# Flags of every second pair written as fp8 by VectorE, and layer 1's first two blocks in another order

**Profiler page.** One profiled execution on the slowest core, in us unless ns is written; L12 is line 12 of the kernel. 1 busy time (PEld: TensorE's weight loads), 2 busy tenths in 40 slices (PEclk: granted clock), 3 DMA queues, 4 the chain that ended last, 5 costly groups with the idle time before them and its releaser, 6 DMA issues.

```text
span 1584.9 us, 42248 instructions
## 1 busy us (share of the span) xinstructions
PE 1340.7 (85%) x18313; PEld 724.7 (46%) x18576; DVE 1036.5 (65%) x1665; ACT 1144.0 (72%) x1109; POOL 357.6 (23%) x593
## 2 busy tenths in 40 slices
PE   6579769788988988898889899898958958989896
PEld 3233323334433433333343344333323338989896
DVE  7866878767887786778778877877735362322233
ACT  0689879889999999999999999999959920000000
POOL 1211332322232332323232423322112110000000
PEclk9799989999999999999999999999989978989998
DMA  7977999999999999999999999999947694978780
GB/s 194 191 137 137 235 179 203 161 214 158 207 174 216 185 178 219 173 214 164 220 171 211 174 219 180 183 211 170 197 75 138 127 191 156 387 264 299 245 298 22
DMA packets 135333, 304.17 MB, mean 192 GB/s; under 512 B 31953, under 2 KB 32017, under 8 KB 135017
## 3 DMA queue, kind: packets, MB, share of 16 engines
q0 software_dynamic: 79824, 219.58, 74.8%
q1 hardware_dynamic: 53017, 77.62, 15.2%
q10 hardware_dynamic: 2304, 4.20, 0.7%
HBM read 386.88 MB, written 66.91 MB: 286 GB/s over the span
## 4 chain that ended last, share of the span: by engine, by line
issue 32%; ACT 26%; PE 24%; DMA 9%; DVE 7%; POOL 1%; SPq 0%; POOLq 0%; DVEq 0%; ACTq 0%
ACT prob L794 18%; PE ps L981 16%; ACT ps L785 6%; PE ps L969 5%; DMA edges<-edge 3%; DMA edge<-adj_t 3%; DVE best L526 2%; DMA off<-rowst 2%; PE ps L1045 1%; DVE off L511 1%; DVE ps L533 1%; ACT rowst L810 1%; PE ps L987 1%; DMA ent<-ent_t 1%; POOL off L397 0%
## 5 line engine op out<-in xcount | busy, mean ns | idle before, releaser
L794 ACT ACTIVATE prob<-ps,t_lo 125x1024 f32<-125x1024 f32 x528 | 580.7, 1100 | 75.5 <-PE ps L969 74.8
L981 PE MATMUL ps<-prob,ent 125*32 125x256 f32 x8448 | 573.0, 389 | 14.7 <-ACT denT L803 14.7
L785 ACT ACTIVATE ps<-s_bc,t_hi 125x1024 f32<-125x1024 f32 x500 | 558.8, 1118 | 15.8
L969 PE MATMUL ps<-off,negrow 128*128 128x512 bf16 x793 | 264.2, 388 | 145.7 <-DVE ps L533 38.4
L981 PEld LDWEIGHTS ps<-prob,ent 125*32 125x32 f32 x8448 | 222.2, 110 | 337.7 <-issue 187.5
L981 PE MATMUL ps<-prob,ones 125*32 125x256 f32 x4224 | 328.8, 383 | 1.9 <-issue 1.9
L526 DVE TENSOR_TENSOR best<-best,off 125x2048 bf16<-125x2048 bf16 x264 | 321.3, 1217 | 1.1
L1045 PE MATMUL ps<-adjb,off 125*128 125x129 f16 x4224 | 251.4, 224 | 36.1 <-DVE ps L729 18.4
L511 DVE TENSOR_SCALAR off<-adjb,code 125x1024 bf16<-125x1024 bf16 x528 | 238.4, 492 | 49.8 <-PE ps L969 45.1
L1045 PEld LDWEIGHTS ps<-adjb,off 125*128 125x128 fp8e4 x4224 | 250.1, 100 | 37.4 <-issue 30.2
L408 POOL DMA_DIRECT2D edges<-edge x214 | 123.5, 577 | 603.7 <-DVE edge L521 594.3
(11 more groups left out here) (122 smaller groups left out, 472.3 us busy)
## 6 DMA issues: line engine op xcount, KB each, us to landing
adjb<-adj_t POOLq DMA_DIRECT2D x264, 512.0 KB, 15.7
edges<-edge POOLq DMA_DIRECT2D x231, 256.0 KB, 13.8
off<-edges SPq DMA_DIRECT2D x77, 768.0 KB, 5.3
edge<-adj_t POOLq DMA_DIRECT2D x33, 512.0 KB, 8.6
s_bc<-s_row SPq DMA_DIRECT2D x8, 512.0 KB, 7.9
ent<-ent_t SPq DMA_DIRECT2D x1, 2112.0 KB, 8.4
x_d<-x SPq DMA_DIRECT2D x8, 260.0 KB, 19.8
xs<-x_t SPq DMA_DIRECT2D x8, 256.0 KB, 12.0
```

The lines of the kernel that those rows point to most:

```text
L785: A.activation(score[g % 2][0:J], s_bc[0:J, b % 2, :], ACT.Relu, bias=t_hi[0:J, jt:jt + 1]).then_inc(relu_in, 1)
L794: A.activation(prob[0:J, g % PROBS, :], score[g % 2][0:J], ACT.Exp, bias=t_lo[0:J, jt:jt + 1]).then_inc(prob_in, 1)
L969: ins = M(score[g % 2][:, h * HALF:(h + 1) * HALF], negrow[:, :], off[:, at + h * HALF:at + (h + 1) * HALF], start=False, stop=True, skip_ ...
L981: ins = M(ps[r * COL:(r + 1) * COL, 4 + k // 2, k % 2 * QUART:(k % 2 + 1) * QUART], side, pr[:, r * QUART:(r + 1) * QUART], start=fresh an ...
```

**Old kernel.**

| what | value |
|---|---|
| median of 3 runs | 1589.49 us (1588.6 to 1595.56) |
| profiled execution, its time and its span | 1586.72 us, 1584.9 us |
| busy over the span: TensorE, ScalarE, VectorE, GpSimd | 85%, 72%, 65%, 23% |
| stretch from 700 to 1140 us (440 us of the sweep): busy ScalarE, TensorE, VectorE | 426.97, 395.52, 345.31 us |
| same stretch: mean granted TensorE clock, DMA busy share | 1.00, 1.03 |
| stretch from 1190 to 1230 us: busy ScalarE, VectorE; DMA share | 37.77, 20.13 us; 0.75 |
| stretch from 1340 to 1585 us (layer 1): busy TensorE; DMA share | 219.38 us; 0.74 |
| stores of flags, as issued | 231 of 256 KB, median 13.8 us from issue to landing |

**Computes.**

```python
# layer 0
scores = (Wh @ a1)[:, None] + (We @ a2)[None, :]      # 8192 x 8192
e = jnp.where(scores > 0, scores, 0.2 * scores)
e = jnp.where(adj > 0, e, NEG_BIG)
h = softmax(e, axis=1) @ entity_embs + item_embs
x = layernorm(x + elu(h))
# layer 1
a = (adj == 1).astype(x.dtype)
x1 = a @ x / jnp.sum(a, axis=1, keepdims=True)
x = layernorm(x + concatenate([x1, x], axis=1) @ weight + bias)
```

**Modification.** Every pair with an odd number, beside pairs 33 to 49, has its flags written as fp8 and stored without a cast. Leaky parts that VectorE would take after its last pair go back to ScalarE: those of tile 26 of the last unit but one, and of tiles 3 and 26 of the last. In layer 1, TensorE takes groups 0 to 8 of block 0, then groups 0 to 8 of block 1, then groups 9 and 10 of block 0 and of block 1; block 1's groups 9 and 10 get two buffers of their own. SyncE's queue issues block 1's loads before the store of the last block's x, which so comes after block 0's first nine groups. The diff, cut to its core:

```diff
+LATE = 2
+SOON = GROUPS - LATE

 def plain(q):
-    return BP <= q < BP + 17
+    return BP <= q < BP + 17 or q % 2 == 1

-VECTOR = {first_pair(u) * PAIR + t for u in range(U) if UNITS[u][0] for t in BY_VECTOR}
+VECTOR = {first_pair(u) * PAIR + t for u in range(U) for t in BY_VECTOR
+          if UNITS[u][0] and first_pair(u) + t // PAIR + LEAD < TOTAL}
...
-                 for v in range(GROUPS)]
+                 for v in range(GROUPS + LATE)]
...
-        def edge_load(sp, b, v):
-            sp.dma_start(edge2[v].bitcast(I16).rearrange("p (k n) -> p k n", k=GROUP),
+        def edge_load(sp, b, v, at=None):
+            at = v if at is None else at
+            sp.dma_start(edge2[at].bitcast(I16).rearrange("p (k n) -> p k n", k=GROUP),
...
             for b in range(BLOCKS):
                 if b == BLOCKS - 1:
+                    for k in range(ESLOTS):
+                        sp.wait_ge(edge_st[k], stores_of(k))
+                    sp.wait_ge(score_in, TOTAL * PAIR)
+                    for v in range(LATE):
+                        edge_load(sp, 1, SOON + v, GROUPS + v)
+                    for v in range(SOON):
+                        sp.wait_ge(e2_used, v + 1)
+                        edge_load(sp, 1, v)
                     store_x1(b)
...
-            for k in range(ESLOTS):
-                sp.wait_ge(edge_st[k], stores_of(k))
-            with sp.Fori(1, BLOCKS) as b:
+            with sp.Fori(2, BLOCKS) as b:
...
             for r in range(BP):
-                if r < LEAD:
-                    relus_behind(TOTAL + r)
                 v, k = divmod(r, GROUP)
...
-                dve.wait_ge(e2_used, (b + 1) * GROUPS)
+                dve.wait_ge(e2_used, 2 * SOON + LATE if first else (b + 1) * GROUPS)
...
+            pe.wait_ge(agg_free, 1)
+            for v in range(SOON):
+                pe.wait_ge(e2_made, GROUP * (v + 1))
+                rows_loaded(v)
+                neighbours(0, v, v)
+                if v == 4:
+                    turn_x1(BLOCKS - 1)
+                if v == 5:
+                    weigh_x1(BLOCKS - 1)
+            pe.wait_ge(agg_free, 2)
+            for v in range(SOON):
+                pe.wait_ge(e2_ld[v], 16)
+                neighbours(1, v, v)
+            for v in range(SOON, GROUPS):
+                pe.wait_ge(e2_made, GROUP * (v + 1))
+                rows_loaded(v)
+                neighbours(0, v, v)
+            for v in range(SOON, GROUPS):
+                pe.wait_ge(e2_ld[v + LATE], 16)
+                neighbours(1, v, v + LATE)
...
-            edges_of(0, 0, {5: lambda: turn_x1(BLOCKS - 1), 6: lambda: weigh_x1(BLOCKS - 1)}, True)
             with pe.Fori(0, BLOCKS // 2 - 1) as two:
-                edges_of(two * 2 + 1, 1, {})
-                edges_of(two * 2 + 2, 0, {})
-            edges_of(BLOCKS - 1, 1, {})
+                edges_of(two * 2 + 2, 0)
+                edges_of(two * 2 + 3, 1)
```

More of the change, by code:

```diff
@@ L239, in gnn_program @@
         x1_st = sem("x1_st")
-        e2_ld = [sem(f"e2_ld{v}") for v in range(GROUPS)]
+        e2_ld = [sem(f"e2_ld{v}") for v in range(GROUPS + LATE)]
         x2_clear = sem("x2_clear")
@@ L293, in stores_of @@
             return 16 * len(range(k, TOTAL - BP, ESLOTS))
-        def edge_load(sp, b, v):
-            sp.dma_start(edge2[v].bitcast(I16).rearrange("p (k n) -> p k n", k=GROUP),
+        def edge_load(sp, b, v, at=None):
+            at = v if at is None else at
+            sp.dma_start(edge2[at].bitcast(I16).rearrange("p (k n) -> p k n", k=GROUP),
                          edges[bass.ds(b * BP + v * GROUP, GROUP)]
-                         .rearrange("k p n -> p k n")).then_inc(e2_ld[v], 16)
+                         .rearrange("k p n -> p k n")).then_inc(e2_ld[at], 16)
         @block.sync
@@ L1029, in _, with neighbours @@
             turn_sums(U - 1)
-            def edges_of(b, n, then, first=False):
+            def neighbours(n, v, at):
+                for t in range(GROUP * PAIR):
+                    for m in range(IT):
+                        ins = M(agg_ps[n][:, m // 3, (m % 3) * XU:(m % 3 + 1) * XU],
+                                edge2[at][0:J, t * IB + m * P:t * IB + (m + 1) * P],
+                                x16_all[:, v * GROUP * PAIR + t, 0:XU], start=False, stop=True,
+                                skip_group_check=True)
+                ins.then_inc(e2_used, 1)
@@ new lines, in rows_loaded @@
+            def rows_loaded(v):
+                due = [k for k in range(BLOCKS) if tiles_ready(k) >= (v + 1) * GROUP * PAIR][0]
+                pe.wait_ge(x2_ld[due], 32 if due < BLOCKS - 1 else 48)
+            pe.wait_ge(agg_free, 1)
[7 more added lines that the diff above has]
+                    weigh_x1(BLOCKS - 1)
@@ L1033, in edges_of @@
+            pe.wait_ge(agg_free, 2)
[9 more added lines that the diff above has]
+                neighbours(1, v, v + LATE)
+            def edges_of(b, n):
                 pe.wait_ge(agg_free, b + 1)
@@ L1034, in edges_of @@
                 for v in range(GROUPS):
[L1035 to L1038, removed]
+                    pe.wait_ge(e2_ld[v], b * 16 if v < SOON else (b - 1) * 16)
                     pe.sem_inc(e2_seen, 1)
-                    if first:
-                        due = [k for k in range(BLOCKS) if tiles_ready(k) >= (v + 1) * GROUP * PAIR][0]
-                        pe.wait_ge(x2_ld[due], 32 if due < BLOCKS - 1 else 48)
@@ L1043, in edges_of @@
[L1043 to L1051, removed]
@@ L1053, in _ @@
-            edges_of(0, 0, {5: lambda: turn_x1(BLOCKS - 1), 6: lambda: weigh_x1(BLOCKS - 1)}, True)
+                    neighbours(n, v, v)
             with pe.Fori(0, BLOCKS // 2 - 1) as two:
-                edges_of(two * 2 + 1, 1, {})
-                edges_of(two * 2 + 2, 0, {})
-            edges_of(BLOCKS - 1, 1, {})
+                edges_of(two * 2 + 2, 0)
+                edges_of(two * 2 + 3, 1)
 def kernel(x, adj, L0_gnn_entity_embs, L0_gnn_W, L0_gnn_a, L1_gnn_weight, L1_gnn_bias):
```

**After the run.** Change in run time: -1.7%.

| | before | after |
|---|---|---|
| median | 1591.05 us (1588.6 to 1595.56) | 1564.34 us (1563.6 to 1565.1) |
| profiled execution's span | 1584.9 us | 1563.3 us |
| 240 to 1140 us: ScalarE busy, VectorE busy | 866.81, 700.97 us | 852.35, 734.77 us |
| same: mean DMA share | 1.03 | 0.94 |
| **from the start to the placing of the last unit's rows** | 1170.6 us | 1186.4 us |

After over before is 0.9829, 95% interval 0.9804 to 0.9854. The last three lines cut the two spans into three stretches. The first cut is where GpSimd places the rows of the last unit, which also comes just before block 0's adjacency is loaded again. The stretches change by +15.8, −23.5 and −13.9 us, together −21.6 us, the difference of the two spans.

What follows compares the result with a forecast made beforehand. ScalarE was taken to pace the sweep, with the DMA engines full beside it, and VectorE's flags of block 0 to hold back layer 1 afterwards. Gains of 24 + 7 + 6 = 37 us gave 1552 us, 1537 to 1570 eight times in ten.

Steps and rivals of the forecast that it cites:

- 24 us at the start of layer 1, because VectorE's second pass over block 0 no longer waits for ScalarE: After the sweep: without three leaky parts in VectorE's queue, block 0's flags end sooner and layer 1 starts 24 us earlier.
- ScalarE's last exponential starts at 1261.3 us: After the sweep: ScalarE finishes before the memset at 1298.6 us, so VectorE's flags of block 0 hold back layer 1.
- 7 us in layer 1, the wait for the last rows of x: In layer 1: the 6.9 us wait for x's last rows goes, as nine groups of block 1 stand in between.
- 6 us won in the sweep, since VectorE has room for 57 us more: In the sweep: shorter stores relieve VectorE's 112.2 us of waits, its longer writes add 57 us; 6 us gained.
- The strongest way to the other side, the sweep growing by all 57 us: In the sweep: longer writes fully delay VectorE's leaky parts, giving about 1615 us; slower by over 0.5% had chance 0.04.

**Why the time came out near the forecast, and which step of the sum failed.**

The prediction was 1552 us (1537 to 1570), from 24 us won at the start of layer 1, 7 us in layer 1 and 6 us in the sweep. The kernel took 1564.34 us against 1591.05 us, 0.9829 of it. That this lies within the range is in part luck: of the three terms one was right, and the errors of the other two, 7 us too little and 22 us too much, partly cancelled. The main cause of the gain is the leaky parts that VectorE no longer takes after its last pair: left out alone, on the kernel before, they brought 20.8 us against the 1588.04 us that it took beside that run. The new order of layer 1 alone brought 11.7 us. The fp8 flags took some of it back: without them the changed kernel runs in 1552.36 us, 0.9769 of those 1588.04 us.

- *24 us at the start of layer 1, because VectorE's second pass over block 0 no longer waits for ScalarE.* Right in size and reason: from the placing of the last rows to layer 1 it is 129.2 us before and 105.7 us after, 23.5 us less. The wait of 29.9 us for ScalarE vanished, and the waits for the loads rose only from 51.9 to 57.0 us. That it is this part and not the lighter stores is shown by the run with the leaky parts alone, where the same stretch is 106.7 us.
- *ScalarE's last exponential starts at 1261.3 us.* This was misread: that is the last exponential on the chain of waits. ScalarE went on to 1276.6 us before. In the changed kernel its end came only 1 us earlier (1275.5 us): the stall of 19.9 us vanished, but the sweep before it was 15.8 us longer and three leaky parts more take some 3 us. Block 0's flags ended later still, so the conclusion held.
- *7 us in layer 1, the wait for the last rows of x.* Mis-sized by half: layer 1 became 13.9 us shorter in the change, and 13.4 us with the order alone. Beside the wait of 6.9 us, the pauses between blocks got 2.6 us shorter, for a reason that stays open, and the same 4224 matmuls were busy 4.5 us less. Of these, some 2.8 us are what the wait had cost behind it. Before it TensorE had been idle for 6.86 us; in the 7 us after it the mean granted clock was 0.56, so most of them were spent at the lower level, 1.2 GHz, and a matmul took 97 ns (6.66 us over 69) in place of 56 ns (10.00 us over 180); 69 times the difference of 41 ns is the 2.8 us. The view is that of the stretches, before:

```profile
1334.00:1341.00 7.00, 6.66 (x69) 6.67 (x70) 0.00 (x0) 0.00 (x0) 0.00 (x0) 0.56 1.00 361
1341.00:1351.00 10.00, 10.00 (x180) 10.00 (x178) 7.61 (x12) 0.00 (x0) 0.00 (x0) 1.00 1.05 390
```

  The columns are the stretch, its length, busy TensorE matmuls, weight loads, VectorE, ScalarE and GpSimd with their counts, granted clock, DMA share, GB/s. In the changed kernel the stretch from 1312 to 1416 us has a clock of 1.00.
- *6 us won in the sweep, since VectorE has room for 57 us more.* This is the step that failed. Up to the placing of the last rows the sweep became 15.8 us longer. The relief of the stores came (VectorE waited 27.0 us for them in place of 112.2 us), but it was worth little if anything: the changed kernel takes 1552.36 us with the old flags and 1548.81 us with the short stores but VectorE's old short writes (which leaves out half of those flags), and the intervals of the two overlap. The longer writes cost 12 us (by the ratios to before) to 15.5 us (by the medians), where nothing was put down for them: that run and the change differ in VectorE's writes alone. The argument took VectorE's idle time of a whole stretch as room. VectorE's work meets TensorE at fixed tiles of each unit: after tile 20 TensorE transposes (turns) the minima of the next unit's mask codes, VectorE then does its statistics on them and three pairs, and only then the leaky part of tile 26. Longer writes lengthen that path, while the idle time lies elsewhere (in the changed kernel VectorE waits 72.0 us for free slots of the ring). From 240 to 1140 us ScalarE's loss before tile 26 grew from 4.2 to 14.9 us, and with each unit's first three pairs written the old way the one trace shows 5.2 us. That the added time is VectorE's writing is shown; that this path carries most of it rests on these sums over traces.
- *The strongest way to the other side, the sweep growing by all 57 us.* The mechanism, leaky parts held up behind longer writes, was the right one, but it cost 12 to 15.5 us and not 57 us.

What stays open: with those three pairs spared the profiled execution took 1553.08 us, but three others 1559.2 to 1560.37 us, so that a gain in time is not shown. And moving TensorE's turn two tiles sooner removed the loss before tile 26 (2.5 us) but made TensorE wait 24.2 us for the minima, 1575.27 us in all. VectorE's lead there is small with the old flags as well (0.2 to 4.5 us in the kernel before, where two tiles are 4.4 us), so this run does not tell the two apart; how much of the loss is the path to tile 26 and how much VectorE's lead at the unit's end was not separated further.

**What to carry to other kernels.**

A leaky part that one engine owes to another must not stand in an in-order queue behind work that waits for something slow; three such parts, of 1.28 us each on VectorE, cost 20.8 us here. An engine that is busy three quarters of a stretch has room only between its meetings with the others: before giving it longer work, follow the path from the last thing it waits for to the next thing that waits for it. And a wait removed on TensorE is worth more than its length where its clock falls behind the pause: here 6.9 us of waiting had cost some 2.8 us more behind it.

**What the runs showed of the hardware.**

VectorE writes 128x2048 flags from bf16 in 687 ns as bf16 and in 1220 ns as fp8, though the fp8 tile is half as large. The Trainium skill, page "DVE: opcode table, instruction layouts, handler registers and perf-mode slots", section "7. Perf-mode slots", says that the mode of four elements per cycle needs source and destination both of 2 bytes, and that with an fp8 stream a one-source operation reaches two at most. The trace agrees: 1220 over 687 ns is a ratio of 1.78, near the two that a step from four elements to two would give.

A store of the same 256 KB of fp8 flags lands after a median of 13.8 us before and 11.9 us in the changed kernel, where about half of the sources (124 of 231, before 17) are half as long; the DMA share from 240 to 1140 us falls from 1.03 to 0.94. That relief by itself moved the time by 3.6 us (1552.36 against 1548.81 us), with intervals that overlap, though the DMA engines had looked full: ScalarE, busy 866.8 of these 900 us, stood beside them.
